# Storing each output tile in one 1 MB transfer instead of two halves of 512 KB

### Which function is being tuned?

```python
pooled = x.mean(axis=(2, 3))                       # x is 4 x 192 x 256 x 256, float32
t = pooled @ w1.T
t = gamma * (t - running_mean) * rsqrt(running_var + EPS) + beta
t = relu(t)
wt = (t @ w2.T + b2).reshape(b * DIM, 1, 3, 3) * tile(MASK, (b, 1, 1, 1))
out = conv_general_dilated(x.reshape(1, b * c, h, w), wt, window_strides=(1, 1),
                           padding=((1, 1), (1, 1)), feature_group_count=b * DIM, ...)
out = out + tile(bias, (b,))[None, :, None, None]
```

### What was edited?

The two transfers of a tile become one. It is issued when the first four rows too are done. The semaphore that told that the last four rows are done goes away, and a buffer's semaphore counts 16 for each tile in place of 32.

```diff
             for k in range(OUT):
-                sp.wait_ge(stored[k], 32 * len(range(k, NT, OUT)))
+                sp.wait_ge(stored[k], 16 * len(range(k, NT, OUT)))
...
             def store(n):
                 i = n % TPG
-                act.wait_ge(b_done, n + 1)
-                act.dma_start(out_g[n // TPG][:, i * FREE + AF:(i + 1) * FREE], out_buf(n)[:, AF:])\
-                   .then_inc(stored[n % OUT], 16)
                 act.wait_ge(done, n + 1)
-                act.dma_start(out_g[n // TPG][:, i * FREE:i * FREE + AF], out_buf(n)[:, 0:AF])\
-                   .then_inc(stored[n % OUT], 16)
+                act.dma_start(out_g[n // TPG][:, i * FREE:(i + 1) * FREE], out_buf(n)).then_inc(stored[n % OUT], 16)
...
                 if n >= OUT:
-                    act.wait_ge(stored[n % OUT], 32 * (n // OUT))
+                    act.wait_ge(stored[n % OUT], 16 * (n // OUT))
...
-                add_tap(rows(ob, RA, ROWS, 0, W - 1), rows(x_n, RA - 1, ROWS - 1, 1, W), n, 2).then_inc(b_done, 1)
+                add_tap(rows(ob, RA, ROWS, 0, W - 1), rows(x_n, RA - 1, ROWS - 1, 1, W), n, 2)
                 dve.wait_ge(ps_full, n + 1)
                 V.tensor_tensor(ob[:, 0:AF], ob[:, 0:AF], ps[:, :], ALU.add).then_inc(done, 1)
```

More of the change, by code:

```diff
@@ L182, in conv_kernel @@
         b_tap0 = sem("b_tap0")
-        b_done = sem("b_done")
         done = sem("done")
```

### Where does the old version spend its time?

The page is one execution under the profiler, slowest core; times in us unless marked ns, Lnnn a source line. Parts: engine busy times, 40 slices in busy tenths (PEclk is TensorE's granted clock), DMA queues, the critical chain, the costliest instruction groups (busy, mean ns, idle before and its releaser), DMA issues.

```text
span 1331.8 us, 8367 instructions
## 1 busy us (share of the span) xinstructions
PE 1074.7 (81%) x2720; PEld 490.5 (37%) x2720; DVE 953.7 (72%) x782; ACT 793.5 (60%) x791; POOL 19.2 (1%) x44
## 2 busy tenths in 40 slices
PE   0003988877989998887898997887788899999998
PEld 0002533433433543333333543333333354444443
DVE  0000767767788787776778886776778888999998
ACT  6877678634567777723666767753466753444443
POOL 0000000000000000000000000000000000000000
PEclk9999999999999899999999999999999999999999
DMA  8999799999999999999999999999999989998555
GB/s 356 422 417 422 299 424 423 425 424 421 417 421 399 375 422 424 418 425 424 404 424 414 375 382 422 424 423 424 424 417 415 386 328 385 387 397 327 210 203 218
DMA packets 100431, 517.64 MB, mean 389 GB/s; under 512 B 11842, under 2 KB 12738, under 8 KB 61988
## 3 DMA queue, kind: packets, MB, share of 16 engines
q1 hardware_dynamic: 45092, 315.76, 58.3%
q10 hardware_dynamic: 55296, 201.35, 37.1%
HBM read 315.74 MB, written 201.33 MB: 388 GB/s over the span
## 4 chain that ended last, share of the span: by engine, by line
DMA 58%; PE 16%; DVE 12%; ACT 9%; issue 2%; SPq 2%; ACTq 1%
DMA out_dram<-outs 52%; PE conv_ps L391 15%; DVE outs L507 9%; DMA slots<-x_dram 6%; ACT outs L353 5%; ACT slots L321 3%; DVE outs L521 3%; SPq L255 2%; ACT outs L352 1%; PE taps_ps L391 1%; ACTq L326 1%; PE hid_ps L391 0%; ACTq L329 0%; ACT L321 0%; ACT h_sb L335 0%
## 5 line engine op out<-in xcount | busy, mean ns | idle before, releaser
L391 PE MATMUL conv_ps<-slots,mats 128*128 128x510 f32 (+3 forms) x2328 | 1018.0, 594 | 120.0 <-DVE outs L521 119.7
L507 DVE SCALAR_TENSOR_TENSOR outs<-slots,taps,outs 128x1020 f32<-128x1020 f32 (+1 forms) x576 | 738.2, 1282 | 236.8 <-ACT outs L353 222.9
L391 PEld LDWEIGHTS conv_ps<-slots,mats 128*128 128x128 f32 x2328 | 442.1, 193 | 686.1 <-issue 680.4
L353 ACT ACTIVATE outs<-slots,bias_sb,taps 128x2040 f32<-128x2040 f32 x192 | 398.1, 2074 | 0.1
L321 ACT ACTIVATE slots<-slots 128x2048 f32<-128x2048 f32 x192 | 364.6, 1899 | 23.7 <-DMA slots<-x_dram 23.6
L352 ACT ACTIVATE outs<-bias_sb 128x8 f32<-128x8 f32 x192 | 41.4, 215 | 489.2 <-DMA out_dram<-outs 398.0
L521 DVE TENSOR_TENSOR outs<-outs,conv_ps 128x1024 f32<-128x1024 f32 x192 | 233.2, 1215 | 15.6 <-PE conv_ps L391 14.4
L391 PE MATMUL conv_ps<-w_sb 128*48 128x144 f32 x144 | 25.6, 340 | 117.1 <-ACT slots L321 116.9
L504 DVE TENSOR_REDUCE group_sums<-sums 128x3 f32<-128x48 f32 x4 | 0.8, 197 | 107.1 <-ACT slots L321 107.1
L391 PEld LDWEIGHTS conv_ps<-w_sb 128*48 128x48 f32 x144 | 20.1, 148 | 120.9 <-issue 116.9
L306 POOL TENSOR_SCALAR_AFFINE_SELECT mats<-taps 128x128 f32<-128x128 f32 x36 | 18.5, 536 | 1223.2 <-PE conv_ps L391 720.4
(11 more groups left out here) (21 smaller groups left out, 8.7 us busy)
## 6 DMA issues: line engine op xcount, KB each, us to landing
slots<-x_dram SPq DMA_DIRECT2D x300, 1024.0 KB, 9.8
out_dram<-outs ACTq DMA_DIRECT2D x384, 512.0 KB, 8.9
halo<-x_dram SPq DMA_DIRECT2D x12, 64.0 KB, 10.5
w_sb<-w_dram SPq DMA_DIRECT2D x2, 144.0 KB
w_sb<-w_dram SPq DMA_DIRECT2D x1, 72.0 KB
w_sb<-b_dram SPq DMA_DIRECT2D x2, 3.0 KB
bn<-gamma_dram SPq DMA_DIRECT2D x2, 0.2 KB
bn<-beta_dram SPq DMA_DIRECT2D x2, 0.2 KB
```

The lines of the kernel that those rows point to most:

```text
L353: act.activation(rows(o, 0, ROWS, 1, W), rows(xt(n), 0, ROWS, 0, W - 1), ACT.Identity, scale=tap(n, 3), bias=bias_sb[:, g:g + 1]).then_inc ...
L391: return nc.tensor.matmul(out_ap, lhsT, rhs, start=start, stop=stop)
L507: return V.scalar_tensor_tensor(o, xr, tap(n, k), o, ALU.mult, ALU.add)
```

### How long did it take before?

| | |
|---|---|
| time, median of 3 runs | 1331.41 us (1328.7 to 1337.85) |
| time of the profiled execution | 1333.71 us |
| its span | 1331.8 us |
| busy: TensorE, VectorE, ScalarE | 1074.7, 953.7, 793.5 us |
| read from HBM, written | 315.74 MB, 201.33 MB |
| mean rate over the span | 388 GB/s |
| chain that ended last, share of DMA out_dram<-outs | 52% |

### What happened to the run time?

The edit saved 1.2% of the run time.

The kernel with one store per tile takes 1316.6 us (median of 6 runs, 1315.12 to 1321.2); the kernel before took 1333.93 us (6 runs, 1328.7 to 1337.85). The ratio is 0.9875, with a 95% interval of 0.9846 to 0.9904: 1.25% faster, where 1332.6 us and no change had been forecast. Every median here is over executions in the chip's fast state; one execution of a later kernel, the late halves of rows, fell in the slower state and is left out.

The account below looks back on a forecast made before the run. It took DMA bytes as the bound until about 1095 us, then VectorE. Only the last store's extra 1.2 us counted: 1331.4 + 1.2 = 1332.6 us, range 1318 to 1350.

Parts of the forecast that it names:

- ScalarE's wait for stores is the form that the full DMA takes; the stretch keeps its length.: Until about 1095 us: DMA full at 422 GB/s, loads fill what stores leave, ScalarE's 398 us wait included; length unchanged.
- Stores of 8 KB packets get a larger share and land sooner, loads later; the sum stays.: Both DMA queues, if they take turns by packets: stores gain share, loads land later, and the sum stays.
- its way to faster: Stores free output buffers earlier and fill the DMA's dips between batches: faster by over 1%, chance 0.18.
- Larger packets save nothing.: Stores' packets, 128 of 8 KB for 256 of 4 KB a tile: no saving, loads and stores both 0.184% per MB.
- The lost lead of 1.14 us is covered while other transfers are queued.: Each tile's last four rows lose a lead of 1.14 us, covered while other transfers are queued.
- The rival of the prediction: Ring of three buffers does not hide the lost lead: 80 us exposed at most, about 1355 us; slower by over 1%, 0.18.
- At the end a whole tile is left to store, 1.2 us more.: Very end of the kernel: 0.52 MB more to store at 422 GB/s, 1.2 us, on the path in full.
- 192 issues less lie in ScalarE's waits.: ScalarE: the change drops 192 issues of about 0.35 us, which lie in its waits.

Follow-up runs that it names:

- the late halves of rows: Kernel before, with both 512 KB halves of a tile's store (4 KB packets) issued only when the whole tile is done: 1359.75 us, ratio 1.0193.
- the six kernels of the table above: Before 1333.93 us, after 1316.6, late 4 KB store 1355.1, late halves of partitions 1337.8, late 4 KB store with 4 KB loads 1333.9, after with 4 KB loads 1334.0.

### Why was the prediction wrong?

**The cause.** The kernel gained 17.3 us mainly because its stores got a larger part of the full DMA, and the output buffers that ScalarE waited for came free earlier: a tile's last store landed 12.0 us after its issue before and 9.2 us after (medians from 166 to 433 us), and ScalarE's wait for stores fell from 398.0 to 303.6 us. In these traces stores and loads took turns by packets: where each queue had 40 to 60% of them, the next packet on the same engine was of the other queue after 97 to 99% of the packets, in the six kernels of the table above, whatever the two sizes. So the bytes went by the sizes. Against loads with packets of 8 KB, stores with packets of 4 KB moved a third of the bytes (0.33 in the trace of the kernel before, while both queues moved data), and stores with packets of 8 KB half (0.52 after). With packets of 4 KB on both it is 0.52, and with 8 KB on the stores against 4 KB on the loads 0.68. The landing times agree. Here is the time that a store of 1 MB needs to land while the DMA is full: 12.3 us with 4 KB packets against loads of 8 KB, 9.2 us with 8 against 8, 9.2 us with 4 against 4, and 8.0 us with 8 against 4. In these four it went by the ratio of the two sizes. As an estimate, if the two queues took turns by packets at 425 GB/s in all, 1.05 MB would pass in 7.4, 4.9, 4.9 and 3.7 us (a third, a half, a half, two thirds of the rate): differences of 2.5, 0 and 1.2 us, where 3.1, 0 and 1.2 us were measured. (The measured times themselves are 4.3 to 4.9 us longer than these sums, which leave out the stores queued ahead and what a store took beyond its bytes where the DMA had room, some 1.4 us as an estimate: 3.9 us in the last batch of the kernel after, less 2.5 us for 1.05 MB at 425 GB/s. Only the differences are read here.)

The moment at which a store comes in beside running loads shows it too. In the kernel after, from 227.107 us on, in steps of 0.306 us (a packet of 8 KB takes 309 ns in the median, and the next one mostly begins 3 ns before its end), 13 packets of the store and 3 of loads begin in the first step, 3 and 13 in the next, 14 and 2 in the one behind it. That is 16 packets in each step for 16 engines, and the counts fit engines that change the queue after each packet.

**How it becomes time.** The output buffers form a ring of three. As an estimate from rows, one round of a buffer is its start on ScalarE (0.2 + 2.1 us), VectorE's four operations (3 x 1.28 + 1.21 us) and the landing of the store's last part. Before, that part took 12.0 us (the median of the row below): 19.4 us a round, 6.5 us a tile. With the bytes that go with a tile there (41 stores and 64 loads of 1.05 MB in that stretch, 2.7 MB a tile), 425 GB/s would allow 6.3 us. The ring was thus slightly slower than the DMA; tiles came late, slots for loads came free late, and at times a queue was empty: loads had under 5% of the bytes in 26 of the 534 half microseconds of that stretch before, and such a half microsecond with stores alone never came after. After, a round is 2.3 + 5.1 + 9.2 = 16.6 us, 5.5 us a tile, well inside 6.3. Then the DMA alone sets the pace: 426 GB/s in place of 419, a load lands 19.0 us after its issue in place of 9.8, and the last batch's gate values (ScalarE's h_sb, computed from the means of the batch) come 18.1 us earlier.

```profile
L329 ACTq DMA_DIRECT2D out_dram<-outs x41: 338/445/541, 167.9 to 429.9; - x41
...
DMA to landing us min/median/max: 8.0/12.0/14.3
```

**"ScalarE's wait for stores is the form that the full DMA takes; the stretch keeps its length."** This is the step that failed. I read a DMA share of 1.02 as a DMA that can give no more. It was full by that column and gave 419 GB/s with 425 in its best slices; after the change it is 1.01 and gives 426. The dips inside a batch were on the page (417, 414, 399 beside 424 and 425). Shown in its place: the ring of output buffers held the DMA back, and ScalarE's 398.0 us of waiting for stores held some real time, most of the 17.3 us that went. The share counts the time that packets are under way, not bytes, and did not show a rate that varied: from 402 to 403 us of the kernel before it is 1.16 with 213 GB/s.

**"Stores of 8 KB packets get a larger share and land sooner, loads later; the sum stays."** The mechanism was right, to the longer landing of loads. The conclusion was wrong, because the queue that gained held the ring that everything else waited for, while the loads had slots to spare. The prediction had the same chain as its way to faster, with a chance of 0.18: stores that free buffers earlier and so fill the dips between batches. That was right but for the place, since the dips that went were mostly those within a batch. By the rates of the three stretches (419, 417 and 422 to 426, 427 and 426 GB/s in 267, 240 and 240 us) they are worth some 12 of the 18 us, as an estimate.

**"Larger packets save nothing."** I had taken that from equal DMA shares per MB of the two queues (0.185 and 0.184%). By the packets' median times from 166 to 433 us it is not quite so: 309 ns for 8 KB of a load and 159 ns for 4 KB of a store, 318 ns for two. For the stores it held all the same: with loads of 4 KB packets, 1333.9 us with store packets of 4 KB and 1334.0 us with 8 KB. For loads it does not hold: the kernel after with loads of 4 KB packets takes 1334.0 us and not 1316.6, 17 us more, at 419 GB/s and not 426 (and two transfers for each load). The slices in which only loads ran agree in direction, 409 to 410 GB/s with 4 KB and 415 to 422 with 8 KB, and the packets of loads in the full stretch too, 159 ns for 4 KB and 309 ns for 8 KB (medians). No run has small packets in one load or large packets in two, so the second transfer may have a part in the 17 us. What also remains open is up to 0.5% of rate (best slices and median microsecond 425 before, 427 after, some 4 us over 900 us) that may belong to store packets against large loads, and not to the share.

**"The lost lead of 1.14 us is covered while other transfers are queued."** Here this held with equal packets and failed with unequal ones. With all packets of 4 KB, early halves took 1334.0 us and one late store 1333.9. With loads of 8 KB and stores of 4 KB, one late store took 1355.1 us and two late halves of rows 1359.75, against 1334.3 for early halves. The lead itself was read from one tile: in 21 of the 41 tiles from 166 to 433 us the two issues lay 0.38 us apart and not 1.14. The rival of the prediction, about 1355 us by a ring of buffers that does not hide the lead, was thus real in this kernel, though it was luck that the number came out to the microsecond, since it rested on a guess of how much the loads would fill; the larger packets took it away along with 17 us that the kernel before had been losing.

**"At the end a whole tile is left to store, 1.2 us more."** The last stores landed in 2.6 us before and 3.9 us after: 1.3 us. The stretch behind the last gate values is 0.8 us longer in all.

**"192 issues less lie in ScalarE's waits."** No run separates them. Late halves of rows took 5 us more than one late transfer with the same packets (1359.75 and 1355.1 us), but their intervals overlap.

The sum: 17.3 us gained. Making the one store late would have cost 21 us (1334.3 to 1355.1 us with packets of 4 KB); giving it packets as large as the loads' brought 38.5 us (1355.1 to 1316.6 us).

### What carries over to other kernels?

Where two queues share a full DMA, look at the size of the contiguous pieces in each: here the queue with the smaller ones got the smaller part, a third with 4 KB against 8, and as buffers waited on it, it held back the whole kernel by most of 17.3 us. Large stores issued late beat small ones issued early here, 1316.6 against 1333.9 us, mainly for that reason; test with the other queue's pieces made equal. And read the GB/s of every slice against the best slice, not the DMA's busy share, before calling a stretch bound by bytes.

### What I had not expected of the hardware

- The two queues alternated packet by packet, after 97 to 99% of the packets where each had 40 to 60% of them: the stores' part of the bytes was 0.33, 0.52 and 0.68 with packets of 4 KB against 8, 8 against 8, and 8 against 4.
- Making every load's packets smaller, in two transfers each, made a kernel faster, from 1355.1 to 1333.9 us: the stores' part rose from 0.35 to 0.52.
- A DMA share of 1.03 went with 419 GB/s, 1.02 with 419, and 1.01 with 417 in one kernel and with 426 in another: the share did not tell the rate.
- A store of 512 KB from 64 partitions took 5.7 us to land in the last batch, where one of 1 MB from 128 partitions took 3.9 us and one of 512 KB from 128 partitions 2.7 us. In the full stretch the same halves cost nothing (426 GB/s).
